# Raw rows are transposed ahead of their layer norm, the norm's scale moves to the products' outputs, and router and shared gate/up become one product

## The diff under test

For a layer norm without weights, norm(y) @ W = rstd * (y @ (W - column means of W)). The change uses this for the prep and for the retention's input. The raw rows (ybuf, y2_next) are transposed, W is centred once on the chip (column means by TensorE, a subtraction by VectorE, ahead of each loop's use), and rstd is applied where the products leave PSUM: as the scale of ScalarE's activations and of VectorE's rotation. The router's 64 columns and the shared expert's 192 become one product of 256 columns by token, so the shared hidden rows are made token by token, and are transposed (four transposes and one ScalarE copy) before the down product. zW is still normed for the gathers, later. `what` goes away. In the retention loop the two rsqrt sequences of a step (prep and next input) become one. PSUM banks and the places of the pieces in each engine's order change with it. In the last prep of a stage the shared expert's hidden rows and down product move into the start of the expert stage.

```diff
             def router_in(p, phase):
-                act.wait_ge(S["logits_done"], p)
-                act.activation(sc[:], bank[:, ROUTER[phase], 0:SUB * E].rearrange("p (s e) -> p s e", e=E), ACT.Sigmoid)\
-                   .then_inc(S["sc_ready"], 1)
+                act.wait_ge(S["gu_sh_done"], p)
+                act.wait_ge(S["scale_z_ready"], p)
+                act.sem_inc(S["gated"], 1)
+                for s in range(SUB):
+                    last = act.activation(sc[:, s], bank[:, GATED[phase] + s // 2, s % 2 * WZ:s % 2 * WZ + E],
+                                          ACT.Sigmoid, scale=scale_z[:, s:s + 1])
+                last.then_inc(S["sc_ready"], 1)
 
             def gate_in(p, phase):
-                act.wait_ge(S["shup_done"], p)
-                act.activation(sg[:], bank[0:F, UP[phase], :], ACT.Silu).then_inc(S["sg_ready"], 1)
+                for s in range(SUB):
+                    last = act.activation(sg[:, s], bank[:, GATED[phase] + s // 2, s % 2 * WZ + E:s % 2 * WZ + E + F],
+                                          ACT.Silu, scale=scale_z[:, s:s + 1])
+                last.then_inc(S["sg_ready"], 1)
+
+            def hidden_in(p, phase):
+                act.wait_ge(S["th_done"], p)
+                act.activation(hT_sh[:], bank[0:F, TURNED[phase], :], ACT.Copy).then_inc(S["hT_sh_ready"], 1)
 
...
-                    router_in(b, 0)
-                    gate_in(b, 0)
                 if now:
                     for m in range(KB):
                         act.wait_ge(S["t2_done"], b * KB + (m + 1))
                         act.activation(hT[:, m, 1:T + 1], bank[:, 4 + m, :], ACT.Identity,
                                        scale=col[:, 2, m:m + 1], bias=col[:, 3, m:m + 1]).then_inc(S["h2T_ready"], 1)
+                if prev:
+                    router_in(b, 0)
+                    gate_in(b, 0)
+                if now:
                     for i, g in enumerate(KEY_BANKS):
                         act.wait_ge(S["kk_done"], b * (HB // 2) + (i + 1))
                         act.activation(kkT[:, 2 * i:2 * i + 2, :], bank[:, g:g + 2, :], ACT.Silu).then_inc(S["kk_ready"], 1)
+                        if i == 1 and prev:
+                            hidden_in(b, 0)
                     act.wait_ge(S["cr_done"], b + 1)
...
-                if prev:
-                    if not now:
-                        fetch_sigmoid()
+                if prev and now:
+                    act.wait_ge(S["gu_sh_done"], b + SEQS)
+                    act.wait_ge(S["scale_z_ready"], b + SEQS)
+                    act.sem_inc(S["gated"], 1)
+                    act.activation(sc[:], bank[:, GATED[1]:GATED[1] + 2, :]
+                                   .rearrange("p c (s w) -> p (c s) w", w=WZ)[:, :, 0:E], ACT.Copy)
+                    gate_in(b + SEQS, 1)
+                elif prev:
+                    fetch_sigmoid()
                     turned_in(b + SEQS, 1)
-                if now:
-                    qk_in((0, 1))
-                if prev:
                     router_in(b + SEQS, 1)
-                if now:
-                    qk_in((2, 3))
-                if prev:
                     gate_in(b + SEQS, 1)
+                if now:
+                    qk_in(range(SUB))
+                if prev and now:
+                    hidden_in(b + SEQS, 1)
+                    for s in range(SUB):
+                        last = act.activation(sc[:, s], sc[:, s], ACT.Sigmoid, scale=scale_z[:, s:s + 1])
+                    last.then_inc(S["sc_ready"], 1)
                 if now:
...
             def prep_turn(p, phase):
-                turn_halves(zW, T3[phase], "z_ready", "t3_done", p * 2 - 2)
-
-            def prep_router(p, phase):
+                turn_halves(ybuf, T3[phase], "y_raw", "t3_done", p * 2 - 2)
+
+            def prep_gated(p, phase):
+                for half in range(2):
+                    pe.wait_ge(S["zT_ready"], p * 2 + (half - 1))
+                    last = by_token(GATED[phase], tile(zT), wz_s, KB, (2 * half, 2 * half + 1))
+                last.then_inc(S["gu_sh_done"], 1)
+
+            def prep_turn_hidden(p, phase):
+                pe.wait_ge(S["hsh_ready"], p)
+                pe.sem_inc(S["gated"], 1)
                 for s in range(SUB):
-                    if s % 2 == 0:
-                        pe.wait_ge(S["zT_ready"], p * 2 + (s // 2 - 1))
-                    for kb in range(KB):
-                        last = pe.matmul(bank[:, ROUTER[phase], s * E:(s + 1) * E], zT[:, kb, s * P:(s + 1) * P],
-                                         gate_s[:, kb, :], start=(kb == 0), stop=(kb == KB - 1))
-                last.then_inc(S["logits_done"], 1)
-
-            def prep_up(phase):
-                for m in range(2):
-                    for kb in range(KB):
-                        last = pe.matmul(bank[0:F, UP[phase] + m, :], wsgu_s[:, kb, m * F:(m + 1) * F], zT[:, kb, :],
-                                         start=(kb == 0), stop=(kb == KB - 1))
-                last.then_inc(S["shup_done"], 1)
+                    last = pe.transpose(bank[0:F, TURNED[phase], s * P:(s + 1) * P], hsh[:, s], ident_s[:])
+                last.then_inc(S["th_done"], 1)
 
             def prep_down(p, phase):
-                pe.wait_ge(S["sc_ready"], p)
-                pe.wait_ge(S["hsh_ready"], p)
-                by_token(DOWN[phase], lambda s, kb: hsh[:, s * P:(s + 1) * P], wsd_s[:, None, :], 1)\
+                pe.wait_ge(S["hT_sh_ready"], p)
+                by_token(DOWN[phase], lambda s, kb: hT_sh[:, s * P:(s + 1) * P], wsd_s[:, None, :], 1)\
                     .then_inc(S["shdown_done"], 1)
+
+            def column_means(dst, w, n, done):
+
+                for kb in range(KB):
+                    last = pe.matmul(bank[:, dst, 0:n], mean_s[:], w[:, kb, :], start=(kb == 0), stop=(kb == KB - 1))
+                last.then_inc(S[done], 1)
 
...
                 if prev:
-                    prep_router(b, 0)
-                    prep_up(0)
+                    prep_gated(b, 0)
                 if now:
                     pe.wait_ge(S["xhat2_ready"], b + 1)
                     turn_tokens(xhat, 4, "t2_done", each=True)
-                if prev and now:
-                    prep_down(b, 0)
                 if now:
                     def key_mix(kb):
                         pe.wait_ge(S["cmix_ready"], b * (KB + 1) + (kb + 1))
                     for i, g in enumerate(KEY_BANKS):
+                        if i == 2 and prev:
+                            prep_turn_hidden(b, 0)
                         if i == 3:
+                            if prev:
+                                prep_down(b, 0)
                             pe.wait_ge(S["kk_ready"], b * (HB // 2) + 1)
                         by_feature(g, wkey_s, i * KB * P, mix[:, 0], "kk_done", ready=key_mix if i == 0 else None)
                     pe.wait_ge(S["cmix_ready"], b * (KB + 1) + (KB + 1))
-                    pe.wait_ge(S["kk_ready"], b * (HB // 2) + 2)
+                    pe.wait_ge(S["kk_ready"], b * (HB // 2) + 3)
                     by_token(0, tile(mix[:, 2]), wcr_s, KB).then_inc(S["cr_done"], 1)
                 if prev:
                     if now:
                         pe.wait_ge(S["kk_ready"], b * (HB // 2) + 3)
                     prep_chosen(b, 0)
-                    if not now:
-                        prep_down(b, 0)
 
             def experts(layer):
                 pe.wait_ge(S["spread_ready"], layer + 1)
                 pe.matmul(bank[:, TOK_BANK, 0:PAIRS], spread[:], pairsel_s[:], start=True, stop=True).then_inc(S["tok_done"], 1)
+                prep_turn_hidden(SEQS * (layer + 1), layer)
...
-                        turn_halves(what, 0, "what_ready", "tw_done", b * 2, halves)
+                        turn_halves(y2_next, 0, "y2n_ready", "tw_done", b * 2, halves)
...
                 if prev:
-                    prep_turn(b + SEQS, 1)
+                    if now:
+                        pe.wait_ge(S["gs_ready"], b * SUB + 2)
+                    else:
+                        prep_turn(b + SEQS, 1)
+                    prep_gated(b + SEQS, 1)
                 if now:
                     pe.wait_ge(S["v3_ready"], b * SUB + SUB)
                     if not prev:
                         pe.wait_ge(S["gs_ready"], 2)
-                    turn_qk((0, 1))
-                    if prev:
-                        pe.wait_ge(S["gs_ready"], b * SUB + 3)
-                if prev:
-                    prep_router(b + SEQS, 1)
-                if now:
-                    turn_qk((2, 3))
-                if prev:
-                    prep_up(1)
-                if prev and not now:
+                    turn_qk(range(SUB))
+                if prev and now:
+                    prep_turn_hidden(b + SEQS, 1)
+                elif prev:
                     prep_chosen(b + SEQS, 1)
-                    prep_down(b + SEQS, 1)
...
+            for i, w in enumerate((wqk_s, wv_s, wg_s)):
```

(170 more changed lines are left out.)

24 lines of the change are left out of this document (15 added, 9 removed).

## The computation

```python
x = x + mixer(layernorm(x))
x = x + ffn(layernorm(x))
x = x + retention(layernorm(x))
x = x + ffn(layernorm(x))

def ffn(x):                                  # x: 2048 x 256
    scores = sigmoid(x @ gate_w)             # 64 experts
    w, ids = grouped_top6(scores, bias)      # w from scores, choice from scores + bias
    y = sum over chosen e of w_e * (silu(x @ w_gate[e]) * (x @ w_up[e])) @ w_down[e]
    return y + (silu(x @ ws_gate) * (x @ ws_up)) @ ws_down      # shared expert, 96 wide

def retention(x):                            # 8 heads, keys 32 wide, values 64 wide
    q, k = rope(x @ Wq), rope(x @ Wk); v = x @ Wv; g = x @ Wg
    o = rmsnorm(((q * s) @ k.T * D) @ v) * g_norm_weight * silu(g)
    return o @ Wo
```

## Where the time went without the edit

| of the profiled execution | |
|---|---|
| its own time; span | 867.8 us; 865.9 us |
| busy in the span: PE, DVE, ACT, POOL | 648.8, 508.6, 226.3, 237.9 us |
| mixer loop, 82 to 138 us | PE busy 49.88 of 56, DVE 44.12, granted clock 0.97 |
| its last steps, 260 to 300 us | PE busy 26.74 of 40, DVE 29.62, clock 0.79 |
| experts(0), 300 to 480 us (with the start of retention) | PE busy 115.70 of 180, clock 0.79 |
| retention loop, 550 to 600 us | PE busy 48.59 of 50, DVE 42.20, clock 1.00 |
| its last steps, 660 to 680 us | PE busy 11.50 of 20, DVE 17.10, clock 0.83 |
| DVE waiting for replicas (line 1296), 395 to 440 us | 18.3 us |

### Its profile

One profiled execution on the slowest core, in us unless ns is written; L12 is line 12 of the kernel. 1 busy time (PEld: TensorE's weight loads), 2 busy tenths in 40 slices (PEclk: granted clock), 3 DMA queues, 4 the chain that ended last, 5 costly groups with the idle time before them and its releaser, 6 DMA issues.

```text
span 865.9 us, 10580 instructions
## 1 busy us (share of the span) xinstructions
PE 648.8 (75%) x3076; PEld 396.4 (46%) x3076; DVE 508.6 (59%) x1520; ACT 226.3 (26%) x433; POOL 237.9 (27%) x181
## 2 busy tenths in 40 slices
PE   3599799799797558865088899999996654899700
PEld 1247457457456224332045667657655532444300
DVE  5443788789667734333264656888848783433406
ACT  2333333333330113222012233252252211322300
POOL 0200200200201047787230221131112003777720
PEclk9989999999998658899588999999999865855955
DMA  9994000000014966944585000300001076595469
GB/s 309 362 331 139 1 25 30 0 24 31 0 56 170 289 172 166 240 70 60 123 236 178 1 1 25 128 0 24 31 1 56 13 236 188 138 234 103 61 170 338
DMA packets 73258, 103.02 MB, mean 119 GB/s; under 512 B 7016, under 2 KB 56919, under 8 KB 72832
## 3 DMA queue, kind: packets, MB, share of 16 engines
q1 hardware_dynamic: 61952, 90.21, 32.8%
q0 software_dynamic: 11264, 12.31, 9.4%
HBM read 74.21 MB, written 32.51 MB: 123 GB/s over the span
## 4 chain that ended last, share of the span: by engine, by line
PE 38%; DVE 22%; issue 12%; DMA 12%; DVEq 7%; POOL 4%; ACT 2%; SPq 1%; POOLq 0%; ACTq 0%
PE bank L819 8%; PE bank L670 8%; DMA acc<-arena,dst_ring 5%; DMA arena<-zrows,src_ring 4%; PE bank L662 4%; PE bank L793 3%; PE bank L937 3%; DVE firsts L1104 2%; DVEq L1108 2%; POOL arena L414 2%; DMA arena<-acc 2%; PE bank L809 2%; PE bank L782 1%; POOL acc L420 1%; SPq L354 1%
## 5 line engine op out<-in xcount | busy, mean ns | idle before, releaser
L670 PE MATMUL bank<-wregion,arena 128*128 128x256 f32 x512 | 120.1, 394 | 9.6 <-DVE arena L1196 9.6
L670 PEld LDWEIGHTS bank<-wregion,arena 128*128 128x128 f32 x512 | 100.1, 198 | 27.3 <-DVE arena L1196 7.2
L1273 DVE SCALAR_TENSOR_TENSOR arena<-arena,bank 64x96 f32<-64x96 f32 x128 | 40.0, 313 | 117.8 <-ACT arena L560 116.7
L662 PE MATMUL bank<-arena,wregion 128*128 128x512 f32 x224 | 102.8, 618 | 6.5 <-DVE arena L1013 4.4
L420 POOL DMA_INDIRECT acc<-arena,dst_ring x64 | 95.3, 1489 | 32.4 <-issue 18.5
L819 PE MATMUL bank<-wregion,arena 128*128 128x512 f32 x192 | 87.0, 609 | 3.2 <-ACT arena L573 3.1
L414 POOL DMA_INDIRECT arena<-zrows,src_ring x64 | 64.4, 1007 | 85.1 <-issue 42.4
L662 PEld LDWEIGHTS bank<-arena,wregion 128*128 128x128 f32 x224 | 44.4, 200 | 61.0 <-issue 51.6
L782 PE MATMUL bank<-ident_s,arena 128*128 128x128 f32 x128 | 34.0, 357 | 40.4 <-DMA arena<-zrows,src_ring 40.2
L819 PEld LDWEIGHTS bank<-wregion,arena 128*128 128x128 f32 x192 | 36.6, 195 | 48.4 <-issue 40.4
L555 ACT ACTIVATE arena<-bank 128x256 f32<-128x256 f32 x64 | 24.6, 384 | 127.0 <-PE bank L782 127.0
(11 more groups left out here) (160 smaller groups left out, 1049.8 us busy)
## 6 DMA issues: line engine op xcount, KB each, us to landing
wgu_ring<-w_gu SPq DMA_DIRECT2D x38, 384.0 KB, 4.7
arena<-acc SPq DMA_DIRECT2D x24, 512.0 KB, 6.8
arena<-w_gu SPq DMA_DIRECT2D x26, 384.0 KB, 6.4
acc<-zero SPq DMA_DIRECT2D x2, 4352.0 KB, 23.6
wdn_ring<-w_down SPq DMA_DIRECT2D x38, 192.0 KB, 6.1
zrows<-zW SPq DMA_DIRECT2D x8, 640.0 KB, 3.5
arena<-w_down SPq DMA_DIRECT2D x26, 192.0 KB, 7.4
acc<-zero SPq DMA_DIRECT2D x2, 2304.0 KB, 16.7
```

Source lines behind the costliest of these rows:

```text
L662: last = pe.matmul(bank[:, dst + m, :], w[:, kb, at + m * P:at + (m + 1) * P], src[:, kb, :], start=(kb == 0), stop=(kb == KB - 1))
L670: last = pe.matmul(bank[:, dst + s // 2, (s % 2) * D:(s % 2 + 1) * D], lhs(s, kb), w[:, kb, :], start=(kb == 0), stop=(kb == blocks_in - 1))
L1273: last = dve.scalar_tensor_tensor(out=h2[rows, j % 2, :], in0=sg2[rows, j % 2, :], scalar=w, in1=bank[rows, 2 + j % 2, F:2 * F], op0=ALU.m ...
```

## A guess before measuring

Bounds: nearly full TensorE and VectorE in the loops, one serial chain in last preps and retention's start. Terms: -4.5 - 4 - 4 - 1.5 + 2 = -12, so 864 us, between 853 and 877.

## On the chip

Change in run time: +3.1%.

| | before | after |
|---|---|---|
| median | 875.7 us | 901.5 us (893.9 to 903.2) |
| ratio, 95% interval | | 1.031 (1.025 to 1.037) |
| profiled execution: span | 865.9 us | 900.5 us |
| mean granted clock of TensorE | 0.853 | 0.817 |
| busy: PE, DVE, ACT, POOL | 648.8, 508.6, 226.3, 237.9 us | 672.6, 505.2, 243.9, 237.6 us |

The account below looks back on a forecast made before the run.

Parts of the forecast that it names:

- The serial chains: Last preps and retention's start: transposes and products run beside the rsqrt, saving 4.5, 4, 4 and 1.5 us in four places.
- the mixer's last prep: Mixer's last prep: 4.65 us of statistics, rsqrt and norm no longer precede the transposes; 4.5 us saved.
- retention's first transposes: Start of retention: the first transposes need no norm, 4 us saved.
- fused product: Mixer's last prep: about 7 us at the lower clock, but half of it starts with the first half of the rows.
- The centring of the weights: Centring the weights hides in VectorE's 18 us wait for the replicas.
- the first combine: First combine: 1.5 us saved, as one of the serial chains.
- retention's last prep: Retention's last prep: the same work as in the mixer's last prep, 4 us saved.
- Retention's steps: Retention loop: 5.5 us of TensorE work becomes 4.0, but the late scale costs some 3; loss 0.7 us per step, 2 in all.
- TensorE's wait of 0.83 us for the hidden rows: Retention loop: TensorE's 0.83 us wait for the shared hidden rows goes away.
- strongest way to a slower kernel: Late scale stalls TensorE 4 us in six loop steps, later norm loads VectorE: 888 us; slower by over 1% had chance 0.08.
- about 0 in sum: Mixer loop: about 3.4 us gained, offset by the new scale ahead of the key mix (2.3 us later) and later norming.
- The gated rows: Mixer loop: TensorE waits 2.17 us for the gated rows behind the norm; about 3.4 us are gained there.

## Afterwards

### Why the prediction was wrong

The forecast was 864 us, 1.4% faster; it took 901.5 us, 3.1% slower.

**The main cause.** The change makes TensorE wait longer in the loop steps, and in the retention loop its clock drops to half behind such a wait. The mixer's three steps and retention's steps 1 and 2 took 46.3 us longer: 20.4 us of it TensorE stood idle, and 25.9 us it was busy longer, with fewer instructions (1327, they were 1342). In retention's steps 1 and 2, which prepare one sequence while the input of a later one is summed, the shared expert's hidden rows come late, since the scale that they need is computed together with that input's. A wait of 1.98 us was followed by 13 and 20 us at a granted clock of 0.50, which costs half of these 33 us, 16.5 us; the two steps together lost 25.8 us. With three useless products put into that wait, and nothing else changed, the two steps took 15.8 us less (the kernel 889.6 us, beside about 898 for the changed one). With the scale computed early, so that the wait was 0.99 us, they took 16.9 us less (882.9 us). Two further traces of the same retention code have 151.1 and 161.5 us for the two steps, beside 156.3; against the shortest of the three the two gains are still 10.6 and 11.8 us. And the kernel before, given 2.5 us of useless ScalarE work a step that lengthens its own wait there from 0.83 to 2.34 us, went from 873.9 to 899.4 us. That the clock costs more than the wait shows in one more trace: in a kernel with retention's code untouched the same wait of 1.99 us was followed by full clock in step 2, and that step took 64.8 us instead of 74.1. The Trainium skill, "TensorE: Matmul & The Clock Gate", section "HAM oscillation — how this bites in real kernels", describes a like case behind longer waits, for DMA: the engine is throttled again between bursts of matmuls, and the price is half of the throttled time. The trace agrees on the price, with 3.78 us for a down product of 1.96 us.

**The serial chains: right in two of four places.** The prediction took 4.5 us off the mixer's last prep and 4 us off retention's first transposes; the traces show 4.3 and 4.9 us. (Its fused product did not run at the lower clock there: it took 3.62 us, not about 7.) The centring of the weights was hidden ahead of the replicas, as said: VectorE still waited 9.1 us for them behind it. The 1.5 us in the first combine came to 0.5 us in the whole step. The 4 us of retention's last prep did not come: from its second sum to the source indices of the expert stage it took 34.7 us, it was 33.8. VectorE's routing began 13.4 us behind that sum, it was 12.6. On VectorE the statistics, the norm of the rows and four passes of the experts' search (MAX8) still come ahead of that routing, only in another order. That this is the cause was not tested. The stretch of experts(0) took 3.4 us less, which the prediction did not have and no run explains.

**Retention's steps: right mechanism, term mis-sized more than tenfold.** The prediction said that the scale comes only after the next sequence's sum, that ScalarE's reads and the scores wait some 3 us for it, and that 0.7 us a step is lost. ScalarE did stand 3.85 us for the scale. But the prediction also let TensorE's wait of 0.83 us for the hidden rows go, and it grew to 1.98 us; and the step counted waiting by its own length, against shorter products, and left the clock out. The two steps lost 11.1 and 14.7 us. The profile before had the warning in it: retention ran at a granted clock of 1.00 with its wait for the hidden rows at 0.83 us, while in the mixer a wait of 2.17 us was followed by four microseconds at 0.62. The prediction's strongest way to a slower kernel, 888 us, also counted stalls alone, at 4 us each.

**The mixer's steps: "about 0 in sum" was 20.5 us in three steps, 14.6 us of them idle time.** Three terms failed. The gated rows, the first product behind the norm, were to come 3.4 us earlier and came 1.8 us earlier, because VectorE waited 5.41 us for GpSimd's product, which the old norm had covered. The fused product is 1.9 us shorter than the two it replaces, and here that bought only idle time: TensorE's wait for the second norm grew from 1.86 to 3.62 us, the next one from 0.26 to 2.82 us, and the keys behind them began at half clock. And the move of the shared down product between the third and fourth key product was passed over: VectorE, in its written order, could not route before it and stood 3.68 us, the choice came late, and TensorE waited 2.00 us for that. With the routing moved ahead of that wait the kernel took 891.7 us instead of about 898, and the three mixer steps 203.2 us, where unedited ones took 213.5 to 217.5 and those of the kernel before 197.0. With the scale alone moved out of the way of the key mix the kernel took 899.8 us, no gain, although the prediction saw that place and the later norm of the rows as the mixer's only new costs.

**What the change is worth without its waits.** With the scales computed early, the routing ahead of the down product and retention's later norm of rows behind the choice, all of the change's arithmetic kept, the ratio to the kernel before was 0.994 (0.991 to 0.997): 5 us gained where the serial terms had promised 14.

### What to carry to other kernels

Price a new wait of TensorE by what runs behind it, not by its length alone: find a wait of about that length in the trace before, read the granted clock after it, and count half of the slow stretch as a likely cost, as the same wait can go either way. Work taken from TensorE just ahead of a wait bought nothing here; put the shorter product's saving where the engine does not wait next. When a change moves a product later in one engine's order, look up who consumes it and what that engine has written behind it, here a whole routing sequence.

### What the runs showed of the hardware

- Useless work made a kernel faster: 2.7 us more matmuls a step, 15.8 us less in two steps of the profiled execution, 8.5 us less by the medians.
- Behind the twelve waits of 0.83 to 1.01 us for the shared hidden rows in retention's steps, over six kernels, the down product took its 2.0 us of full clock. Of six waits of 1.98 or 1.99 us five were followed by half clock and one was not; all three of 2.34 us, in the kernel before with ScalarE work added, were. It is not a fixed rule of length: in the kernel with the useless products a wait of 2.69 us later in the step was followed by full clock in step 2 (eight small products in 1.00 us) and by half clock in step 1 (1.81 us).
- The half clock outlasts the wait by far, and under full load: 20.00 us of 20.00 busy at 0.50, for a wait of 1.98 us.
- A small VectorE instruction of 0.16 us took 2.18 us when GpSimd's product of 128x1024 elements, 2.35 us long, ran beside it, as the timeline of DVE shows for the kernel with the mixer's scale moved early:

```profile
88.85 0.16 DVE L1021 SCALAR_TENSOR_TENSOR newton<-newton 128x4 f32<-128x4 f32 x1
89.08 2.18 DVE L1023 SCALAR_TENSOR_TENSOR rstd<-newton,rstd 128x4 f32<-128x4 f32 x1
```

The Trainium skill, "SBUF — State Buffer", section "SBUF: two separate sides", says that a VectorE instruction with two inputs in SBUF and a GpSimd instruction that reads SBUF lock each other out for the length of one. The trace agrees: that instruction reads two tiles, and it ended at 91.26 us, as GpSimd's did at 91.25:

```profile
88.90 2.35 POOL L413 TENSOR_TENSOR arena<-arena 128x1024 f32<-128x1024 f32 x1 [11.62 <-ACT arena L548]
```
